# Output product, norm, ternary product and store of the last layer in one phase, block by block

**Profiler page.** The page is one execution under the profiler, slowest core; times in us unless marked ns, Lnnn a source line. Parts: engine busy times, 40 slices in busy tenths (PEclk is TensorE's granted clock), DMA queues, the critical chain, the costliest instruction groups (busy, mean ns, idle before and its releaser), DMA issues. The chain is left out here.

```text
span 5287.4 us, 69100 instructions
## 1 busy us (share of the span) xinstructions
PE 4323.0 (82%) x25928; PEld 1876.0 (35%) x25928; DVE 3629.5 (69%) x5046; ACT 2183.8 (41%) x3346; POOL 1916.1 (36%) x1127
## 2 busy tenths in 40 slices
PE   6899996637899787797999999978996777777775
PEld 2333332213222335442333333334443444444443
DVE  6788885564777221247888888733227999999995
ACT  1677775202466422353555555521113333333331
POOL 0000000110344100003666666620005888888882
PEclk8999998868899898897999999988997777777777
DMA  3111000002100002233020200035001000000000
GB/s 124 35 29 30 14 11 22 0 0 65 37 16 10 20 5 96 85 146 95 21 53 21 52 21 21 9 133 104 0 2 36 9 6 9 9 9 6 9 6 20
DMA packets 192698, 184.67 MB, mean 35 GB/s; under 512 B 67181, under 2 KB 165445, under 8 KB 191756
## 3 DMA queue, kind: packets, MB, share of 16 engines
q1 hardware_dynamic: 188236, 172.24, 12.1%
q10 hardware_dynamic: 4160, 8.39, 0.4%
HBM read 114.09 MB, written 59.87 MB: 33 GB/s over the span
## 5 line engine op out<-in xcount | busy, mean ns | idle before, releaser
L1383 ACT ACTIVATE a2e_st<-ps,fp_cols 128x512 f32<-128x512 f32 (+1 forms) x832 | 529.4, 685 | 470.5 <-PE ps L1237 467.4
L2465 ACT ACTIVATE e_heads<-ps 128x1024 f32<-128x1024 f32 (+1 forms) x416 | 403.0, 1020 | 775.6 <-PE ps L2421 775.6
L1154 POOL TENSOR_TENSOR a2acc<-a2acc,a2e_st 128x1536 f32<-128x1536 f32 (+1 forms) x176 | 619.3, 3519 | 262.4 <-ACT a2e_st L1383 259.2
L2518 POOL TENSOR_TENSOR sum_a<-e_heads 128x1024 f32<-128x1024 f32 (+1 forms) x208 | 488.8, 2350 | 520.5 <-ACT e_heads L2465 519.8
L1016 DVE TENSOR_REDUCE a2mx_part<-ps 128x1 f32<-128x512 f32 (+1 forms) x1024 | 532.7, 565 | 92.4 <-PE ps L998 90.9
L2522 POOL TENSOR_TENSOR sum_a<-sum_a 128x512 f32<-128x512 f32 (+5 forms) x624 | 509.0, 816 | 48.9
L2501 DVE TENSOR_TENSOR e_heads<-e_heads,ps 128x2048 f32<-128x2048 f32 (+1 forms) x208 | 475.6, 2287 | 7.1
L1237 PE MATMUL ps<-a2q_st,a2k_st 128*128 128x512 f16 (+3 forms) x1664 | 472.1, 382 | 4.9 <-PEq L69 4.9
L1016 DVE TENSOR_REDUCE a0mx_part<-ps 128x1 f32<-128x512 f32 (+1 forms) x768 | 401.8, 567 | 89.6 <-PE ps L998 86.4
L2410 PE MATMUL ps<-q_heads,k_heads 96*128 96x128 bf16 (+1 forms) x3328 | 313.1, 253 | 177.9 <-ACT e_heads L2465 163.9
L2421 PE MATMUL ps<-max_top,neg_identb 128*128 128x512 bf16 (+1 forms) x832 | 299.9, 498 | 135.8 <-DVE max_top L2491 91.3
(11 more groups left out here) (381 smaller groups left out, 6833.8 us busy)
## 6 DMA issues: line engine op xcount, KB each, us to landing
w<-in_L_ffn_w SPq DMA_DIRECT2D x16, 1024.0 KB, 7.4
a2q_st<-scr_q SPq DMA_DIRECT2D x45, 256.0 KB, 4.8
scr_k<-k_part SPq DMA_DIRECT2D x32, 256.0 KB, 2.4
scr_q<-q_part SPq DMA_DIRECT2D x32, 256.0 KB, 2.4
scr_o<-a2on SPq DMA_DIRECT2D x32, 256.0 KB, 2.3
attended<-scr_o ACTq DMA_DIRECT2D x4, 2048.0 KB, 22.7
a2k_st<-scr_k SPq DMA_DIRECT2D x9, 800.5 KB, 11.7
scr_v<-values SPq DMA_DIRECT2D x26, 256.0 KB, 2.4
```

Of the source, the lines that this page charges most:

```text
L1154: eng.tensor_tensor(a, first, e_st[0:kw, t % E_SLOTS, heads_, :], ALU.add).then_inc(mine, 1)
L1383: last = act.activation(to, src, ACT.Exp, scale=exp_scale[0:kw, :])
L2465: act.activation(e_st[0:kw, u % E_SLOTS, HP * half:HP * half + HP, :], half_unit(u, half), ACT.Exp).then_inc(exp_done, 1)
L2518: pool.tensor_tensor(a, e[:, 0:8, :], e[:, 8:16, :], ALU.add).then_inc(sum_step, 1)
```

**Starting point.**

| | us |
|---|---|
| time, median of 3 runs | 5288.85 (5288.84 to 5291.36) |
| profiled execution, time | 5289.07 |
| profiled execution, span | 5287.4 |
| first matmul of the output product, from the start of the span | 5209.48 |
| TensorE busy in the span | 4323.0 (82%) |
| VectorE busy in the span | 3629.5 (69%) |
| ScalarE busy in the span | 2183.8 (41%) |

**Computes.**

```python
# _L3_xattn_ref, last line: heads -> output product
return _merge_heads(heads) @ Wo.T
# _L3_ffn_ref
scale = jnp.maximum(act_scale, 1e-05)
x_int = jnp.clip(jnp.round(x / scale), -QB, QB)          # QB = 127
x_dq = x_int * scale
w = ternary_weight.astype(jnp.float32) - 1.0             # -1, 0 or 1
return jnp.einsum('bsi,oi->bso', x_dq, w) + bias
...
x = x + jnp.tanh(g_xattn[3]) * _L3_xattn_ref(_layernorm(x), ctx_1024, ctx_1024, ...)
x = x + jnp.tanh(g_ffn[3]) * _L3_ffn_ref(_layernorm(x), ternary_weight, bias, act_scale)
```

**Change tried.** The three functions behind the attention become one phase, `out_and_ffn_l3`. All four weights and constants are loaded at the start of the last attention, by the list that loaded only Wo there before. Each block of 512 tokens goes through output product, add, norm, quantising, ternary product, eviction, gated add and its own store of 512 KB. The norm is the same `BlockNorm`, with one bank in place of two for the variance and for the spread. The quantised values stay integers and go to the ternary product in bf16 (whole numbers up to 127, and weights of -1, 0 and 1); ScalarE takes the rounding constant off as it writes them, and multiplies by the scale as it takes the product out. The diff, without its empty lines:

```diff
@@ -2529,54 +2529,169 @@
     attention_over_heads(nc, C, W["q256"], heads_kv, C.hT, later)
-def out_l3(nc, C, w_o):
-    linear(nc, C.hT, w_o, C.ps, DC,
-           lambda eng, bank, m, t: eng.scalar_tensor_tensor(
-               out=C.xT[:, m, t], in0=bank, scalar=C.gates[:, 3:4], in1=C.xT[:, m, t],
-               op0=ALU.mult, op1=ALU.add))
-def ffn_l2_and_xattn_l3(nc, C, A, W):
+class LastWeights:
+    def __init__(self, nc, held):
+        self.w_o = tile(nc, held, "w_o_last", [P, DC, D])
+        self.w_int = tile(nc, held, "w_int", [P, DC, D], I32)
+        self.bias = tile(nc, held, "bias_last", [P, DC])
+        self.scale = tile(nc, held, "act_scale", [P, 2])
+    def loads(self, A):
+        return [(self.w_o[:, :, :], features(A["L3_xattn_Wo"])), (self.w_int[:, :, :], features(A["L3_ffn_ternary_weight"])),
+                (self.bias[:, :], column(A["L3_ffn_bias"])),
+                (self.scale[:, 0:1], A["L3_ffn_act_scale"].partition_broadcast(P))]
+def last_stages(nc, C, A, W, out):
     with ExitStack() as held:
-        w_o = tile(nc, held, "w_o_last", [P, DC, D])
+        L = LastWeights(nc, held)
         with ExitStack() as inner:
             heads_kv = HeadTiles(nc, inner)
             ffn_l2(nc, C, A, W, heads_kv)
-            xattn_l3(nc, C, A, W, heads_kv, [(w_o[:, :, :], features(A["L3_xattn_Wo"]))])
-        out_l3(nc, C, w_o)
-def ffn_l3(nc, C, A, W):
+            with nc.allow_non_contiguous_dma("bias vector, one feature a partition"):
+                xattn_l3(nc, C, A, W, heads_kv, L.loads(A))
+        out_and_ffn_l3(nc, C, L, out)
+def out_and_ffn_l3(nc, C, L, out):
     top = 127.0
+    OUT, PRODUCT = 0, 6
     with ExitStack() as held:
-        w_i = tile(nc, held, "w_int", [P, DC, D], I32)
-        w = tile(nc, held, "w_ternary", [P, DC, D])
-        bias = tile(nc, held, "bias", [P, DC])
-        y = tile(nc, held, "ffn_out", [P, DC, T])
-        scale = tile(nc, held, "act_scale", [P, 2])
-        with nc.allow_non_contiguous_dma("bias vector, one feature a partition"):
-            layer_norm(nc, C, C.xT, C.hT, loads=[(w_i[:, :, :], features(A["L3_ffn_ternary_weight"])), (bias[:, :], column(A["L3_ffn_bias"])),
-                 (scale[:, 0:1], A["L3_ffn_act_scale"].partition_broadcast(P))])
-        with phase(nc, "step") as (block, step):
+        N = BlockNorm(nc, held, C.xT, C.hT, first_bank=2, narrow=True)
+        w = tile(nc, held, "w_ternary", [P, DC, D], BF16)
+        ints = tile(nc, held, "act_ints", [P, 2, DC, TW], BF16)
+        y = tile(nc, held, "ffn_out", [P, 2, DC, TW])
+        magic = tile(nc, held, "less_magic", [P, 1])
+        with phase(nc, *BlockNorm.SEMS, "prepared", "out_ready", "x_added", "limited", "shifted_up", "ints_ready", "product_ready",
+                   "y_ready", "x_final", "stored") as (block, *sems):
+            sems, (prepared, out_ready, x_added, limited, shifted_up, ints_ready, product_ready, y_ready, x_final,
+                   stored) = sems[:len(BlockNorm.SEMS)], sems[len(BlockNorm.SEMS):]
+            scaled = sems[7]
+            @block.sync
+            def _(sp):
+                for b in range(TB):
+                    sp.wait_ge(x_final, b + 1)
+                    sp.dma_start(features(out)[:, :, N.cols(b)], C.xT[:, :, N.cols(b)]).then_inc(stored, 16)
+                sp.wait_ge(stored, 16 * TB)
+            @block.tensor
+            def _(pe):
+                def project(b):
+                    if b:
+                        pe.wait_ge(x_added, b)
+                    for m in range(DC):
+                        for k in range(DC):
+                            last = pe.matmul(C.bank(OUT + m), L.w_o[:, k, m * P:(m + 1) * P], C.hT[:, k, N.cols(b)],
+                                             start=k == 0, stop=k == DC - 1)
+                    last.then_inc(out_ready, 1)
+                def mean(b):
+                    pe.wait_ge(x_added, b + 1)
+                    N.mean(pe, C, sems, b)
+                def ternary(b):
+                    pe.wait_ge(ints_ready, b + 1)
+                    if b:
+                        pe.wait_ge(y_ready, b)
+                    for m in range(DC):
+                        for k in range(DC):
+                            last = pe.matmul(C.bank(PRODUCT + m), w[:, k, m * P:(m + 1) * P], ints[:, b % 2, k, :],
+                                             start=k == 0, stop=k == DC - 1)
+                    last.then_inc(product_ready, 1)
+                project(0)
+                project(1)
+                mean(0)
+                for b in range(TB):
+                    if b + 1 < TB:
+                        mean(b + 1)
+                    N.variance(pe, C, sems, b)
+                    if b + 2 < TB:
+                        project(b + 2)
+                    N.spread_out(pe, C, sems, b)
+                    if b:
+                        ternary(b - 1)
+                ternary(TB - 1)
             @block.vector
             def _(dve):
-                h = C.hT[:, :, :]
-                dve.tensor_copy(w[:, :, :], w_i[:, :, :]).then_inc(step, 1)
-                dve.tensor_scalar(scale[:, 0:1], scale[:, 0:1], 1e-5, None, ALU.max).then_inc(step, 1)
-                dve.wait_ge(step, 2)
-                dve.tensor_scalar(w[:, :, :], w[:, :, :], 1.0, None, ALU.subtract)
-                dve.reciprocal(scale[:, 1:2], scale[:, 0:1]).then_inc(step, 1)
-                dve.wait_ge(step, 3)
-                dve.tensor_scalar(h, h, scale[:, 1:2], top, ALU.mult, ALU.min).then_inc(step, 1)
-                dve.wait_ge(step, 4)
-                dve.tensor_scalar(h, h, -top, MAGIC, ALU.max, ALU.add).then_inc(step, 1)
-                dve.wait_ge(step, 5)
-                dve.tensor_scalar(h, h, MAGIC, scale[:, 0:1], ALU.subtract, ALU.mult).then_inc(step, 1)
-        linear(nc, C.hT, w, C.ps, DC,
-               lambda eng, bank, m, t: eng.activation(y[:, m, t], bank, ACT.Identity, bias=bias[:, m:m + 1]),
-               on_scalar=True)
-        add_gated(nc, C, y, 7)
+                def add(b):
+                    x = C.xT[:, :, N.cols(b)]
+                    dve.wait_ge(out_ready, b + 1)
+                    dve.scalar_tensor_tensor(out=x, in0=C.ps[:, OUT:OUT + DC, :], scalar=C.gates[:, 3:4], in1=x,
+                                             op0=ALU.mult, op1=ALU.add).then_inc(x_added, 1)
+                def quantise(b):
+                    h = C.hT[:, :, N.cols(b)]
+                    dve.wait_ge(scaled, b + 1)
+                    dve.tensor_scalar(h, h, L.scale[:, 1:2], top, ALU.mult, ALU.min).then_inc(limited, 1)
+                    dve.wait_ge(limited, b + 1)
+                    dve.tensor_scalar(h, h, -top, MAGIC, ALU.max, ALU.add).then_inc(shifted_up, 1)
+                def finish(b):
+                    x = C.xT[:, :, N.cols(b)]
+                    dve.wait_ge(y_ready, b + 1)
+                    dve.scalar_tensor_tensor(out=x, in0=y[:, b % 2], scalar=C.gates[:, 7:8], in1=x,
+                                             op0=ALU.mult, op1=ALU.add).then_inc(x_final, 1)
+                dve.memset(magic[:, :], -MAGIC)
+                dve.tensor_scalar(w[:, :, :], L.w_int[:, :, :], 1, None, ALU.subtract)
+                dve.tensor_scalar(L.scale[:, 0:1], L.scale[:, 0:1], 1e-5, None, ALU.max).then_inc(prepared, 1)
+                dve.wait_ge(prepared, 1)
+                dve.reciprocal(L.scale[:, 1:2], L.scale[:, 0:1]).then_inc(prepared, 1)
+                dve.wait_ge(prepared, 2)
+                add(0)
+                add(1)
+                N.center(dve, C, sems, 0)
+                for b in range(TB):
+                    if b + 1 < TB:
+                        N.center(dve, C, sems, b + 1)
+                    N.invert(dve, sems, b)
+                    if b + 2 < TB:
+                        add(b + 2)
+                    N.scale(dve, C, sems, b)
+                    quantise(b)
+                    if b:
+                        finish(b - 1)
+                finish(TB - 1)
+            @block.scalar
+            def _(act):
+                def round_off(b):
+                    act.wait_ge(shifted_up, b + 1)
+                    if b >= 2:
+                        act.wait_ge(product_ready, b - 1)
+                    act.activation(ints[:, b % 2], C.hT[:, :, N.cols(b)], ACT.Identity, bias=magic[:, :]).then_inc(ints_ready, 1)
+                def take_out(b):
+                    act.wait_ge(product_ready, b + 1)
+                    if b >= 2:
+                        act.wait_ge(x_final, b - 1)
+                    for m in range(DC):
+                        last = act.activation(y[:, b % 2, m, :], C.bank(PRODUCT + m), ACT.Identity, scale=L.scale[:, 0:1],
+                                              bias=L.bias[:, m:m + 1])
+                    last.then_inc(y_ready, 1)
+                N.square(act, sems, 0)
+                act.wait_ge(prepared, 2)
+                for b in range(TB):
+                    if b + 1 < TB:
```

(15 more changed lines are left out.)

**Estimate beforehand.** No engine fills the 78 us end; the engines take turns. Following four blocks (norm matmul groups 3.67 us, VectorE about 7 us a block) put the end near 5264, 23 us less; forecast 5266 us, range 5258 to 5276.

**Outcome.** The edit hardly moved the run time (-0.35%).

The kernel became faster by about 0.35%: 5274.65 us median against 5290.57 for the kernel before beside it, ratio 0.9965 with a 95% interval of 0.9955 to 0.9975; the two medians lie 15.9 us apart, 0.30%. One of the eight executions of the kernel after was a slow one (7269.87 us, with a granted TensorE clock of 0.556 on average) and stays out of the ratio; the other seven took 5269.26 to 5279.26 us. The profiled execution took 5269.75 us with a span of 5267.8.

A forecast was written before the change was run, and what follows sets the result against it.

The forecast's parts named there:

- the engines take turns and no one fills the end: Behind the last attention, 78.0 us: TensorE works 46.5 of it, VectorE 31.4, ScalarE 12.3, mostly one at a time.
- five seams and most of the store leave the path: Five of six phase seams go; of the 2 MB store, issued 7.2 us before the end, only the last quarter stays.
- The store of the last quarter: Behind the last gated add, only the last quarter of the output store remains, about 3 us.
- the first block's product: The first block's output product comes before anything else, about 5 us, at the lower clock at first.
- bf16 takes 16 us of TensorE down to 4: Ternary product: four bf16 matmuls of 512 columns took 1.04 us, so four blocks need about 4 us, not 15.98.
- TensorE about 35 us of work, VectorE 29, ScalarE 17: Work left per engine in the end after the change, with one quantising pass moved from VectorE to ScalarE.
- The sum: Four blocks followed through the new order: last add near 5259 us, end near 5264, 23 us less.
- The strongest way to slower: In-order queues let blocks overlap not at all: 86 us against 78 for the end, 5297 us total; slower 0.03.

**Why the prediction was right, and which of its sizes was off.**

The main cause of the 18.4 us is twofold, in nearly equal halves that add. With the ternary product alone changed to bf16, in the old phases, the end of the kernel, from the first matmul of the output product to the end of the span, shrank from 77.9 to 68.7 us; with the new block order alone, the product left in fp32, it shrank to 68.5; with both it is 59.5. Of the 9.4 us that the block order gave, the seams between the phases and the store are 6.4 by reading the two traces, and the overlap of the blocks about 3.0. That the halves add so closely is in part chance: with TensorE kept busy in its waits by matmuls that nobody reads, the end of the new kernel is 56.1 us, and that is 12.4 less than with the product in fp32 and no such matmuls, not 9.0.

- **That the engines take turns and no one fills the end.** Right. TensorE was busy 46.5 of 78 us before; after, it is busy 22.4 of 23.5 us from the second block's output product on, with the other two beneath it. The single phase needs this overlap: with the same instructions in it, but one block wholly after the other, the end took 92.1 us, more than before.
- **That five seams and most of the store leave the path.** Right, and by reading they are 6.4 us: 3.6 us for the four seams ahead of the last add, and 5.0 in place of 7.8 us behind it, which holds the fifth. The store of the last quarter was put at about 3 us; it landed in 2.7, but 5.0 us passed from the last add to the end of the span, and the sum had allowed that much (5259 to 5264). With the product left in fp32, the work beside these gained only about 3.0 us (9.4 - 6.4). That this is little because the pipeline has to fill with the first block's product and to run out through the last block's chain is an argument that no run tested.
- **That bf16 takes 16 us of TensorE down to 4.** Right in kind, off in size. The four products were priced at the full clock, 1.04 us each. In the kernel after, the last one took 1.89. The cause is the granted clock: once the output products were through, TensorE stood idle for 4.43 us ahead of the third block's spread (the small matmuls that copy the norm's factor over all partitions), and its clock fell from 1.00 to 0.50, from 2.4 to 1.2 GHz, for all that followed. The two last spreads took 2.08 us in place of 1.16 for the same reason. With the waits filled by matmuls that nobody reads they took 1.16, and the last product 1.04.
- **TensorE about 35 us of work, VectorE 29, ScalarE 17.** VectorE measured 29.8, ScalarE 16.6, TensorE 39.2. With matmuls that nobody reads put into its waits, the clock stayed at 1.00 from the third block's norm on, and without these (3.63 + 2.33 + 2.32 us) TensorE had 34.4 us: the forecast of its work holds at the full clock.
- **The sum.** The end was forecast at 54.6 us (5209.4 to 5264) and took 59.5, all of the difference ahead of the last add (49.6 forecast, 54.5 measured). This is the term that was mis-sized: the last two blocks were reckoned at the full clock. Keeping TensorE busy gave 3.4 us of the 4.9 back (56.1 us). Of the other 1.5, about 1.0 is the first block's product, put at about 5 us, which took 5.96, and everything behind it waits for it; the rest was not traced to single steps. So the gain was 18.4 us and not 23. The time of 5274.65 us lies in the range of 5258 to 5276 and above the forecast of 5266, and that it lies inside is in part luck: with executions 10 us apart, the median came 1.4 us under the upper end, and single executions of 5278.33 and 5279.26 us lay above it.
- **The strongest way to slower**, blocks that overlap not at all, was put at 86 us for the end. The kernel made that way took 92.1, with the clock at 0.65 to 0.75: the mechanism is real, and the program order is what keeps it away.

The Trainium skill, "TensorE: Matmul & The Clock Gate", Part 1, section "What's actually happening", says of the clock that "the default state is throttled, and activity releases the throttle". The traces here agree: the clock was 0.50 over the last two blocks, where TensorE had waits, and 1.00 over the same blocks when the waits were filled with matmuls.

**What to carry to other kernels.**

Fusing phases takes out the seams (here, with the shorter store, 6.4 us), but it pays only if the new program order overlaps the blocks: with the blocks one after the other the fused phase was 14.2 us longer than the six phases it replaced. So write down each engine's order and follow the first and the last block through it. Where TensorE was the fullest engine, the work taken from it came off the end nearly one for one (9.2 us of its busy time, 9.0 of the end), so a cheaper product and the new order added. In a short pipeline like this one, price the last blocks at the lower TensorE clock too: here it fell to 0.50 in a wait of 4.43 us, once the dense work was done, and that cost 3.4 us.

**What the runs showed of the hardware that was not expected.**

36 matmuls of pure extra work made the end 3.4 us shorter: 8.3 us of added TensorE time, put into waits, was more than paid back by the clock of the steps behind it.

Up to the output product the programs of the six kernels are nearly alike, but in their profiles it began anywhere from 5208.3 to 5216.9 us, a spread of 8.6 us. Stretches of the end that kernels share repeat closely: from the first to the last output product 23.38 us passed in each of the three kernels with overlapping blocks, and from the first one to the quantising 38.80 and 38.79 us in the two with separate phases. A change of a few microseconds at the end of a long kernel is judged by the length of that stretch in the trace before it is judged by the whole time.
